# A transformer tower on one core: the first batch through the head alone, the last expert stage in two units

## The edit

The head takes batch 0 alone: work item 0 is batch 0, item 1 is batch 1 (its norms and keys stand between the slots of pair 0, table P0), and item w from 2 on is pair w-1. The ids are loaded and turned into features in three cuts instead of two. `weights` takes the mean over the outputs out of the second layer's weights and bias on the chip, and puts 0.1 and beta into the residual weights, so the first layer norm needs no mean. Pairs 0 and 7 have their tokens in plain order, pairs 1 to 6 in that of the heads. The expert stage of the last pair runs in two units, one of tiles 0 to 5, with its value products from slot 57 of the last pair on, and one of tiles 6 and 7. Slot tables of the other stages are new too. The operations of `gating` (22 small ones on VectorE in a unit) are the same, now once for each unit.

The diff, cut to its core (`u` is a unit; `norm`, semaphores and slot table of each unit hang on it):

```diff
+BY_HEAD = tuple(range(1, PAIRS - 1))
...
-CUTS = (0, LAYOUT["w1"][0], LAYOUT["wq"][0], LAYOUT["wv"][0], WIDTH)
+CUTS = (0, LAYOUT["w1"][0], LAYOUT["wres"][0], LAYOUT["wq"][0], LAYOUT["wv"][0], WIDTH)
+WORK = PAIRS + 1
...
-WARM0, WARM, WARM_T = 14, 10, 12
-V_FIRST, V_FIRST_ACT = 38, 37
+WARM0, WARM, WARM_T = 14, (2, 8), 12
...
+P0 = {
+    "SQA": 1, "LNA2": 6, "LNA2_POOL": 5, "LNB": 10, "LNB_POOL": 10, "SQB": 10, "LNB2": 13, "LNB2_POOL": 15,
+    "T": 22, "T_ACT": (21, 23)}
+P1 = {
+    "SQA": 12, "LNA2": 21, "LNA2_POOL": 17, "LNB": 29, "LNB_POOL": 22, "SQB": 31, "LNB2": 35,
+    "LNB2_POOL": 39, "T": 46, "T_ACT": (46, 46), "V": 63, "V_ACT": (63, 63)}
...
-L = {
-    "FIN0": 63, "FIN1": 17, "FIN2": 19, "LN": 16, "SQ": 19, "LN2": 26, "T": 33, "T_ACT": 29, "R": 35,
-    "R_ACT": 30, "L": 40, "GATE": (31, 32, 35, 35, 35, 46, 46), "GATE_ACT": (42, 56), "E1": (35, 37, 40),
-    "E1_ACT": (33, 35, 46), "E2": (45, 45, 46), "E2_ACT": (52, 52, 58), "YB": (46, 49, 56, 56),
-    "Y": (46, 49, 56, 56), "Y_DVE": (48, 59, 61, 63), "LN_POOL": 7, "LN2_POOL": 38,
-    "Y_POOL": (49, 63, 55, 63)}
...
+LAST_PARTS = ((0, 4, 6), (6, 7, 8))
+L = ({
+    "FIN": (57, 60), "LN": 61, "SQ": 68, "LN2": 67, "LN2_POOL": 55, "T": 75, "T_ACT": 72, "R": 82,
+    "R_ACT": 77, "L": 90, "GATE": (86, 86, 91, 93, 97, 106, 107), "GATE_ACT": (85, 100), "E1": (87, 91, 96),
+    "E1_ACT": (79, 94, 95), "E2": (104, 106, 112), "E2_ACT": (100, 103, 104), "YB": (106, 113, 121),
+    "Y": (115, 121, 127), "Y_DVE": (112, 118, 125), "Y_POOL": (114, 89, 119)}, {
+    "FIN": (66, 74), "LN": 74, "SQ": 73, "LN2": 80, "LN2_POOL": 92, "T": 90, "T_ACT": 91, "R": 93,
+    "R_ACT": 92, "L": 100, "GATE": (94, 100, 102, 106, 109, 113, 124), "GATE_ACT": (97, 111),
+    "E1": (109, 116, 125), "E1_ACT": (107, 115, 120), "E2": (124, 126, 127), "E2_ACT": (117, 127, 127),
+    "YB": (124,), "Y": (127,), "Y_DVE": (127,), "Y_POOL": (119,)},)
+UNITS = ((0, (0, 4, 8), F),) + tuple((i, (0, 8), F) for i in range(1, PAIRS - 2)) + ((PAIRS - 2, (0, 8), Z),) + tuple(
+    (PAIRS - 1, parts, f) for parts, f in zip(LAST_PARTS, L))
+def active(i, slot):
+    if i < PAIRS - 1:
+        return [(i - 1, slot)] if i else []
+    return [(u, slot + SLOTS * (i - PAIRS + 1)) for u in range(PAIRS - 2, len(UNITS))]
...
-        four_cols = (slice(0, 2 * QT), slice(2 * QT, GCOL))
+        four_cols = (slice(0, QT // 2), slice(QT // 2, 2 * QT), slice(2 * QT, GCOL))
...
+            load_columns(0)
+            load(1, load_w1)
+            load_columns(1)
+            load(2, load_tok)
+            load_columns(2)
+            load(3, load_qk)
+            load(4, load_rest)
...
+            def store(i, b2):
+                if i in BY_HEAD:
+                    dst, src = out[2 * i + b2, :, :].rearrange("(h d) c -> d h c", d=KD), o[64 * b2:64 * b2 + 64, :, :]
+                else:
+                    dst, src = out[2 * i + b2, :, :].rearrange("(t q) c -> q t c", q=128), o[:, 4 * b2:4 * b2 + 4, :]
+                sp.dma_start(dst, src).then_inc(stored, 16)
+            for u in units[:PAIRS - 1]:
+                sp.wait_ge(y_pool, u.pool0 + 4 * W_SUM)
                 for b2 in range(2):
-                    dst = out[2 * i + b2, :, :].rearrange("(h d) c -> d h c", d=KD)
-                    sp.dma_start(dst, o[64 * b2:64 * b2 + 64, :, :]).then_inc(stored, 16)
-            for n in range(PAIRS):
-                store(n, n == PAIRS - 1)
+                    store(u.i, b2)
+            for b2 in range(2):
+                sp.wait_ge(y_pool, units[PAIRS - 1].pool0 + (b2 + 1) * W_LAST)
+                sp.wait_ge(y_dve, 2 * (b2 + 1))
+                store(PAIRS - 1, b2)
...
+            def value_products(u, t0, t1):
+                par = u.i % 2
+                if u.i in BY_HEAD:
+                    for n in range(8):
+                        for g4 in range(4):
+                            q, s2 = g4 // 2, g4 % 2
+                            for b2 in range(2):
+                                last = pe.matmul(bank("FIN", u.u, s2)[half(b2), 512 * q:512 * q + 256],
+                                                 v[quarter(g4), par, b2, n, :], m[quarter(g4), b2, :, n, :],
+                                                 start=(n == 0), stop=(n == 7), skip_group_check=True)
+                    return last
+                for b2 in range(2):
+                    lo, hi = max(t0, 4 * b2), min(t1, 4 * b2 + 4)
+                    if lo >= hi:
+                        continue
+                    for n in range(8):
+                        for g4 in range(4):
+                            q, s2 = g4 // 2, g4 % 2
+                            for c in range(2):
+                                last = pe.matmul(
+                                    bank("FIN", u.u, s2)[half(c), 512 * q + 32 * lo:512 * q + 32 * hi],
+                                    v[quarter(g4), par, b2, n, :],
+                                    m[quarter(g4), b2, 2 * (lo - 4 * b2) + c:2 * (hi - 4 * b2):2, n, :],
+                                    start=(n == 0), stop=(n == 7), skip_group_check=True)
+                return last
...
+            def ffn(u, slot):
+                f, t0, t1 = u.f, u.parts[0], u.parts[-1]
+                for n, (lo, hi) in enumerate(zip(u.parts, u.parts[1:])):
+                    if slot == f["FIN"][n]:
+                        if n == 0:
+                            pe.wait_ge(v_sb, 2 * u.i + 2)
+                        if n == 0:
+                            free("FIN", u.u, 0)
+                            free("FIN", u.u, 1)
+                        pe.wait_ge(mtd, HH * u.i + hi)
+                        last = value_products(u, lo, hi)
+                        if hi == t1:
+                            last.then_inc(u.fin_ps, 1)
...
+            pe.wait_ge(load_w1, 16)
             for step in range(4):
                 tokens(0, step)
+            warm(WARM[0], bank("H1", 0))
             tokens(1, 0)
+            tokens(1, 1)
             pe.wait_ge(load_qk, 16)
             free("QK")
             for n in range(HEADS // 2):
                 last = pe.matmul(bank("QK")[:, n * C:(n + 1) * C], k("wq")[:, n * 128:(n + 1) * 128], k("wk"),
                                  start=True, stop=True)
             last.then_inc(qk_ps, 1)
-            for step in range(1, 4):
-                tokens(1, step)
-            pe.wait_ge(ln_dve[1], 1)
-            warm(WARM, ring[RING - 1])
+            tokens(1, 2)
+            tokens(1, 3)
+            for step in range(4):
+                tokens(2, step)
+            pe.wait_ge(first_dve, 12)
+            warm(WARM[1], bank("H1", 2))
             turned(0)
...
+            sines(0, four_cols[0], 3)
             hidden(0)
-            squares(0, 0)
+            sines(1, four_cols[1], 3)
+            act.wait_ge(tok_ps, 1)
+            nc.scalar.activation(sq[0][:, 0:4, :].rearrange("q (r x) c -> q r x c", r=2), first_tokens[:, :, :, 0:C],
+                                 ACT.Square).then_inc(first_sq, 1)
+            hidden(1)
             act.wait_ge(qk_ps, 1)
             nc.scalar.activation(qk[:, :, :].rearrange("q n c -> q (n c)"), bank("QK")[:, 0:HEADS // 2 * C],
                                  ACT.Copy, scale=SCORE_SCALE).then_inc(qk_sb, 1)
-            hidden(1)
-            squares(1, 0)
-            act.wait_ge(h_sb, 2)
-            act.wait_ge(tok_ps, 2)
-            nc.scalar.copy(tok[:, :, :].rearrange("q t c -> q (t c)"), bank("TOK", 1)[:, :]).then_inc(tok_sb, 1)
-            keys_out(0, 0, 0)
-            sines(1)
+            act.wait_ge(first_dve, 9)
+            nc.scalar.activation(sq[0][:, 0:4, :], xc[1][:, 0:4, :], ACT.Square).then_inc(first_sq, 1)
+            tokens_out(1)
+            hidden(2)
+            sines(2, late_cols[0], 3)
+            tokens_out(2)
+            act.wait_ge(t_ps, 1)
+            nc.scalar.copy(*keys(0, 0, 0)).then_inc(kf_sb, 1)
+            sines(2, late_cols[1], 4)
...
+            def weights():
+                wide_wres = k("wres").rearrange("q (x c) -> q x c", x=2)
+                residual, hidden_bias = wide_wres[:, :, C:], wide_wres[:, :, 0:C]
+                nc.vector.tensor_reduce(wsum[:, 0:2], hidden_bias, AX.X, ALU.add).then_inc(weighed, 1)
+                nc.vector.tensor_reduce(wsum[:, 2:3], k("w2"), AX.X, ALU.add).then_inc(weighed, 1)
+                nc.vector.scalar_tensor_tensor(out=residual, in0=residual, scalar=0.1,
+                                               in1=k("brow").rearrange("q (x c) -> q x c", x=2),
+                                               op0=ALU.mult, op1=ALU.add).then_inc(weighed, 1)
+                dve.wait_ge(weighed, 2)
+                nc.vector.tensor_scalar(wsum[:, 3:6], wsum[:, 0:3], -1.0 / C, None, ALU.mult).then_inc(weighed, 1)
+                dve.wait_ge(weighed, 4)
+                nc.vector.tensor_tensor(hidden_bias, hidden_bias, wsum[:, 3:5].unsqueeze(2).to_broadcast([128, 2, C]),
+                                        ALU.add).then_inc(weighed, 1)
```

(196 more changed lines are left out.)

896 lines of the change are left out of this document (457 added, 439 removed), and 13 rows, old and new, of tables (F, Z).

## The program it belongs to

```python
B, S, C, H, KD, E = 16, 512, 64, 8, 64, 6
# token stage: 24 Fourier features of four integer ids
x  = concat(w * sin(ang), w * cos(ang))                      # [B, S, 24]
h1 = relu(x @ W1 + b1)                                       # 128 hidden
h2 = h1 @ W2 + b2                                            # 64
h  = layernorm(h2) * gamma + beta + 0.1 * (x @ Wres + bres)
# attention: 8 query heads, one key head and one value head
n = layernorm(h)
q, k, v = n @ Wq.T, n @ Wk.T, n @ Wv.T
q = q.reshape(B, S, H, KD).transpose(0, 2, 1, 3)
v = (n @ Wv.T).transpose(0, 2, 1).reshape(B, S, KD)          # [B, C, S] read as [B, S, KD]
ctx = softmax(q @ k.T / sqrt(8)) @ v
ctx = ctx.transpose(0, 2, 1, 3).reshape(B, H * KD, S)
h = h + (Wo @ ctx).transpose(0, 2, 1)
# experts: the best two of six, each of three layers 64x64
n = layernorm(h)
p = softmax(relu(n @ rw1 + rb1) @ rw2 + rb2)
top_w, top_i = top_k(p, 2)
experts = relu(relu(n @ e1 + b1) @ e2 + b2) @ e3 + b3        # all six
h = h + sum(experts[top_i] * softmax(top_w))
```

## The kernel as it stood

| what | value |
|---|---|
| time, median of 3 (range) | 669.39 us (668.46 to 669.62) |
| profiled execution: its own time, its span | 672.91 us, 671.1 us |
| granted TensorE clock, mean | 0.983 |
| TensorE busy | 644.7 us, 96% |
| VectorE busy | 539.1 us, 80% |
| ScalarE busy | 476.0 us, 71% |
| GpSimd busy | 279.7 us, 42% |
| TensorE on the chain that ended last | 90% |

### One profiled run, no edit

The page is one execution under the profiler, slowest core; times in us unless marked ns, Lnnn a source line. Parts: engine busy times, 40 slices in busy tenths (PEclk is TensorE's granted clock), DMA queues, the critical chain, the costliest instruction groups (busy, mean ns, idle before and its releaser), DMA issues.

```text
span 671.1 us, 26756 instructions
## 1 busy us (share of the span) xinstructions
PE 644.7 (96%) x11632; PEld 360.9 (54%) x11632; DVE 539.1 (80%) x1068; ACT 476.0 (71%) x1193; POOL 279.7 (42%) x354
## 2 busy tenths in 40 slices
PE   7699999999999999999999999999999999999974
PEld 6345555555555466555655465555655555555653
DVE  4588678988788887989788887989889897977555
ACT  2388885887668866887668867697758875888331
POOL 1134112704763175622945156630947037311372
PEclk9799999999999999999999999999999999999978
DMA  4000000000000000000000000000000000000001
GB/s 173 1 2 2 2 2 3 2 2 2 19 4 2 2 3 19 3 2 2 4 19 2 2 3 20 2 2 3 3 19 2 2 3 19 2 2 2 4 2 32
DMA packets 9428, 6.66 MB, mean 10 GB/s; under 512 B 8672, under 2 KB 8672, under 8 KB 9184
## 3 DMA queue, kind: packets, MB, share of 16 engines
q1 hardware_dynamic: 9312, 4.97, 2.6%
HBM read 2.87 MB, written 2.10 MB: 7 GB/s over the span
## 4 chain that ended last, share of the span: by engine, by line
PE 90%; DVE 5%; ACT 2%; issue 1%; POOL 1%; DMA 1%; ACTq 0%; SPq 0%; DVEq 0%; POOLq 0%
PE s_bank L470 33%; PE s_bank L438 32%; PE s_bank L560 5%; PE s_bank L450 4%; PE s_bank L662 3%; PE s_bank L627 3%; PE s_bank L638 3%; PE s_bank L480 2%; ACT p L742 1%; PE s_bank L491 1%; PE s_bank L533 1%; PE s_bank L507 1%; PE s_bank L602 1%; PE s_bank L518 1%; POOL st L1177 1%
## 5 line engine op out<-in xcount | busy, mean ns | idle before, releaser
L742 ACT ACTIVATE p<-s_bank,nmax 128x512 f32<-128x512 f32 x512 | 347.3, 690 | 122.2 <-DVE nmax L868 121.7
L868 DVE TENSOR_REDUCE nmax<-s_bank 128x1 f32<-128x512 f32 x512 | 323.3, 681 | 36.2 <-PE s_bank L438 35.7
L438 PE MATMUL s_bank<-kf,g 64*64 64x512 f32 x2048 | 255.6, 597 | 1.1 <-DVE g L949 0.8
L470 PE MATMUL s_bank<-p,woz 64*64 64x256 f32 x4096 | 245.6, 378 | 1.8 <-ACT g L748 1.4
L470 PEld LDWEIGHTS s_bank<-p,woz 64*64 64x64 f32 x4096 | 153.6, 133 | 116.5 <-issue 37.6
L295 POOL TENSOR_TENSOR woz<-cst,rz 128x256 f32<-128x256 f32 x126 | 77.3, 634 | 246.9 <-DVE rz L874 246.9
L438 PEld LDWEIGHTS s_bank<-kf,g 64*64 64x64 f32 x2048 | 73.2, 134 | 91.2 <-issue 47.9
L742 ACT ACTIVATION_READ_ACCUMULATOR p<-s_bank,nmax 128x1 f32 x512 | 105.4, 206 | 0.0
L880 DVE STREAM_TRANSPOSE m<-s_bank 128x512 f32<-128x512 f32 x64 | 45.7, 714 | 24.5 <-PE s_bank L470 24.5
L1177 POOL TENSOR_TENSOR st<-st,power 128x8 f32<-128x8 f32 x24 | 39.5, 1644 | 37.7 <-DVE st L895 37.7
L304 POOL TENSOR_TENSOR y<-y,gt 128x768 f32<-128x768 f32 x28 | 41.3, 1475 | 17.6 <-DVE y L1094 17.6
(11 more groups left out here) (118 smaller groups left out, 504.4 us busy)
## 6 DMA issues: line engine op xcount, KB each, us to landing
tower_out<-o SPq DMA_DIRECT2D x16, 128.0 KB, 2.6
cst<-consts SPq DMA_DIRECT2D x1, 1070.0 KB, 8.5
e2t<-ids SPq DMA_DIRECT2D x1, 768.0 KB, 5.8
cst<-consts SPq DMA_DIRECT2D x1, 416.0 KB, 6.3
cst<-consts SPq DMA_DIRECT2D x1, 288.0 KB, 3.7
e2t<-ids SPq DMA_DIRECT2D x1, 256.0 KB, 3.5
cst<-consts SPq DMA_DIRECT2D x1, 3.0 KB, 1.8
```

The lines of the kernel that those rows point to most:

```text
L438: last = pe.matmul(double[half(q), 512 * r:512 * r + 512], g[half(r), a // 2 % 2, a % 2, first:first + 64], kf[half(r), par, a // 4, :], s ...
L470: last = pe.matmul(bank("PV", i, a)[half(q), 512 * hh:512 * hh + 256], woz[half(r), kept, 2 * mm + hh, :], keys[:, q, :, :], start=(part = ...
L742: nc.scalar.activation(p[:, 8 * kept + c % 8, :], bank("S", i, c - r)[:, 512 * r:512 * r + 512], ACT.Exp, bias=nmax[:, c % 16:c % 16 + 1], ...
L868: nc.vector.tensor_reduce(nmax[:, c % 16:c % 16 + 1], bank("S", i, c - r)[:, 512 * r:512 * r + 512], AX.X, ALU.max, negate=True).then_inc( ...
```

## Forecast, written ahead of the run

TensorE was taken to bound the middle, a chain of small operations the head, and VectorE the tail. 669.4 us less 5.5 in the head and 5 in the tail gave 659 us, with a range of 653.5 to 665.5.

## Timing with the edit

The kernel needs nearly the same time, 0.47% less.

The kernel takes 667.28 us after the change (median of 12, 665.97 to 668.80) against 669.83 us before (median of 12, 668.46 to 673.47). The ratio is 0.9953, 95% interval 0.9936 to 0.9970.

A forecast was written before the change was run, and what follows sets the result against it.

The forecast's parts named there:

- The head, 5.5 us less: Start to first scores: four-tile norms 4 us, token result 1.5, transposes and key copies 1, less 1 given back by TensorE.
- The token result: Head: token result (11.72 us before) comes about 1.5 us earlier, through smaller features, held back by operations on the weights.
- The norms from there on: Head, token result to first transposes: norms on four tiles instead of eight take 8 us instead of 12.3, 4 us less.
- TensorE was to give back 1 us: Head: TensorE does pair 1's token stage ahead of the transposes, which may cost 1 us of the gain.
- the 1 us forecast: Head: transposes and key copies give another 1 us.
- The middle, nothing: Middle of the kernel: TensorE sets the pace, no matmul is removed, new slot tables move work of engines with room; no change.
- Shorter value products, 1 us in each of pairs 0 and 7: Pairs 0 and 7: shorter value products cost TensorE about 1 us in each, 2 us together.
- The tail, 7 us less before the value products: Last value products to last output: norm of six tiles beside last heads, VectorE the bound; 7 us less, 5 after value-product cost.
- The second gating: Tail: VectorE has a second gating, some 5 us of operations that don't shrink, set against the gain.
- The way to the other side: Pair 0 scores stall on batch 1 norms and pair 1 tokens; gatings queue with outputs; about 671 us, chance of slower 0.05.

The follow-up runs named there:

- The seven traces: Two of the kernel before, one after, and four of it changed: old tables, plain order, one unit, old tables with pair 0 values in halves; spans 663.2 to 679.5 us.

## Review

### Why the prediction was wrong

The forecast was 659 us, 10.4 less than before, with a range of 653.5 to 665.5. The kernel takes 667.28 us, 2.55 less in medians. The head gained what was forecast, and the rest of the kernel gave most of it back. The main cause: of the 6.0 us that the kernel is ahead at the first scores of pair 1, 2.7 are lost up to the first scores of pair 2, where the value products of pair 0 pause for 1.78 us, and 2.8 in pairs 2 to 6, where the new slot tables bring two waits into each pair (0.38 and 0.32 us). So only 0.5 are left where the last pair starts (552.84 us against 553.37 in a trace of the kernel before). The last pair, from which about 6 us were expected, is 0.4 us shorter in the same traces (112.26 against 112.63).

1. **The head, 5.5 us less: right in its sum, with misses that cancel.** Against a trace of the kernel before whose scores ran at the full clock, the first scores start 5.0 us earlier (22.97 against 27.95), the first scores of pair 1 6.0 us earlier. The token result was put 1.5 us earlier and is 0.5 (VectorE's first operation on it starts at 10.95 instead of 11.48). The norms from there on were put 4 us shorter and are 5.9 (they end at 17.31 instead of 23.70): an operation on four tiles costs 0.42 us where one on eight costs 0.69, GpSimd's power fell from 1.64 to 1.04 us, and the mean of the first norm is gone. TensorE was to give back 1 us and gives back 2.4, as it has the tokens of pair 1 and dummy matmuls until 19.7. Transposes to first scores gained the 1 us forecast. The row for the first scores (29.45) that the forecast used was itself from an execution with half the clock from 24.3 to 34.5 us: its first 40 score records took 7.03 us and not 4.60.

2. **The middle, nothing: wrong, and the step that failed first.** The prediction said that TensorE is the limit there, that no matmul is taken away, and that new slots move only work of engines with room. TensorE was busy for 439.8 of 440 us, and afterwards for 435.25: a full engine can't gain from a new order, but it can lose. In the new tables four steps of gating (slots 37 to 39) stand just ahead of VectorE's first expert activation (slot 40), and queries that need the bank it reads wait 0.32 us in a pair; the value products wait 0.38 us for an exponential. With the old slot tables of the middle pairs put back, and all the rest of the change kept, the kernel takes 664.19 us, 3.1 less, TensorE is idle for 0.35 us of 420 instead of 4.22, and the stretch from the first scores of pair 2 to those of pair 7 is 385.05 us, against 388.65 with the new tables and 385.82 before the change. That isolates the tables as a whole; which entries of them are needed wasn't tried.

3. **Shorter value products, 1 us in each of pairs 0 and 7: too small for pair 0, too large for pair 7.** They hold the same columns in twice as many matmuls. In pair 0 they take 2.97 us, a pause of 1.78 us, and 1.20 us, from 97.91 to 103.86, where the long form takes 3.7: 2.2 us more. With the short form in pairs 1 to 6 as well the kernel takes 680.50 us, 2.2 more for each pair, and each set has such a pause, 1.35 us in the mean. When the 256 records were cut into two runs of 128, with scores and weighted products between, the pause was gone. In pair 7, cut into four runs, the value products take 7.1 us in all, 0.16 of it a pause; the two runs of the kernel before take 7.1 too, 0.99 of it a pause. The forecast had no pause in its sum.

4. **The tail, 7 us less before the value products: too large.** With the last pair's experts in one unit the kernel takes 669.64 us, so two units are worth 2.4 us. The second gating was in the sum, but too much was set against it: behind the last value products VectorE is busy for 23.26 us instead of 19.78, since a gating of two tiles has the same operations at 0.17 us each as one of eight at 0.21. The stretch behind them shrank by 3.0 us (32.35 to 29.34), not by 7, and 1.3 of these are no work of the experts: from the last output to the end it is 2.4 us instead of 3.7, with one unit as with two, since one store follows the last output instead of two. In the same stretch TensorE pauses for 1.86 us at 636.96 with nothing waited for, and the chain that ended last runs through that pause; the kernel before has one of 0.99 us ahead of the end of its value products. The stretch from the first scores of the last pair to the end of its value products grew by 2.6 us (80.28 to 82.92): 0.9 us more in which TensorE is idle (1.92 against 0.99) and 1.7 more in which it is busy. With one unit it is longer still (83.79), so the second unit isn't the reason; what is stays open. The forecast had no term for this growth.

5. **The way to the other side was half right, with too high a time.** It said that batch 1's norms and pair 1's token stage would stall the scores of pair 0; they did not, since pair 0 gained another 1.1 us between its first scores and those of pair 1. It also said that the two gatings would stand in line with the outputs, and they do (643.0 to 659.0 us). The 671 us that it gave are 3.7 above the measured time.

What stays open: the traces on which this account rests differ by 0.9 us in span and the medians by 2.55, since the kernel before was traced in an execution of 667.83 us, below its median of 669.83. A part of the gain may be clock. The half clock falls in other places in each traced execution: the mean granted clock of the last stretch was 0.84 in that trace and 0.90 after. Over whole executions it is 0.993 to 0.999 in the 12 of the kernel after, and 0.981 to 0.993 in 33 of the kernel before that were timed beside the experiments. Of these 33, the 12 with 0.990 or more took 669.0 us in the median and the 15 with 0.986 or less 671.0. Where in the kernel their clock was low isn't known.

### What to carry to other kernels

Where an engine is busy for the whole of a stretch, a new order of slots has only a cost there: look at each repeated wait, since two waits of 0.7 us together in a pair took nearly half of what the head had won. Price small operations by their number too, and not by their columns alone: a unit cut in two has every small operation of VectorE twice (0.17 us for 12 elements, 0.21 for 48), and the same columns in twice as many matmuls took TensorE 4.3 us instead of 3.7, and a pause. Before a row carries the sum, look at the granted clock of its stretch and compare the profiled execution's time with the median (here 672.91 and 669.39 us).

### What the runs showed of the hardware

A dense run of short matmuls can outrun the supply of its instructions. In the kernel after, the pause is at 100.88 to 102.66 us. The DMA view of the window from 96 to 106 us:

```profile
DMA  0200000000000000020000000000000002000000
q8 instruction: 3, 0.05, 1.8%
```

There are three packets of instructions in 10 us, 4 us apart (the slices are 0.25 us long), 0.05 MB together. The 192 records ahead of the pause, each with a weight load, took 2.97 us. Cut into two runs of 128 records with longer work between them they have no pause. That is no safe length: 128 records of 64 columns behind 48 short ones paused for 0.99 us after the 90th, at the end of the kernel before.

The seven traces have 22 such pauses of over 0.12 us behind the head, the shortest 0.16 and the longest 1.86 us. Each ends 1.2 to 1.5 us after a packet of 16 KB on that queue has ended, whatever its own length: in the kernel after the packet of 100.31 us takes 0.92 us and the pause ends 1.43 us behind it, and the packet of 636.08 us takes 1.36 and the pause of the tail ends 1.38 behind it. The packets of that kernel are never less than 3.2 us apart. That the refill is what was waited for is inferred from these times; no run changed the supply of instructions alone, and the profile calls the wait "issue".

"Runtime: NRT & Kernel Launch" of the Trainium skill, section "Instruction fetch mechanics", says that instructions are refilled in blocks of 16 KiB, 256 instructions each, by a DMA queue that the sequencer drives. The sizes agree (0.05 MB in three packets). The same section says that the fetch is hidden, since instructions are issued more slowly than the memory is filled. In these dense runs it was not hidden: 384 instructions were issued in 2.97 us, and a pause of 0.8 to 1.8 us lies in each of the eleven dense runs of 256 such records in these traces.

The granted clock fell behind a wait. In the kernel with the value products of pair 0 in halves, TensorE was idle for 3.57 us up to 123.51 us, and from 123.5 to 126.9 us it had half the clock (0.50 granted); eight score records took 1.93 us there and 1.04 at the full clock.
